# The gated matrix-memory attention of a decoder layer, made one stage on one core

## The edit

`L3_xattn` becomes one stage and joins `FUSED`; `gate_sums` and `memory_norm` go. Semaphores in the six stages before are 47, in the one stage 44.

The two gate weights lie side by side with 16 empty columns between them, so that a job gives 48 rows: input gates in rows 0 to 15, forget gates in 32 to 47. There are two jobs, one per half of the tokens. Softplus, scans and parts go by halves. ACT sums the next weights behind the second half's softplus, and copies the values, two tiles ahead of the loop and six in its first units. POOL masks the queries of batches 0 and 1 at the stage's start; its sets of compared pieces are 5, 2, 4 and 1. The loop over units is the same for PE. DVE does the memory norm of batches 0 to 2 in steps between the weightings (`memory_steps`, a generator: one `yield` a unit), ACT their squares, POOL the products with the norm's scale. The last batch's steps and the final layer norm by halves (`Finish`) come behind the loop. Masked queries of even batches and the weights of units lie in a free part of the weights region (`g.gap`).

```diff
-    L["L3_xattn"] = dict(wi=channel_rows(a["L3_xattn_Wi"]), wf=channel_rows(a["L3_xattn_Wf"]),
-                         bi=few(a["L3_xattn_bi"].reshape(16, 1)), bf=few(a["L3_xattn_bf"].reshape(16, 1)),
+    apart = np.zeros((16, 1), a["L3_xattn_bi"].dtype)
+    L["L3_xattn"] = dict(wif=channel_rows(np.concatenate([a["L3_xattn_Wi"], np.zeros_like(a["L3_xattn_Wi"]),
+                                                          a["L3_xattn_Wf"]], 1)),
+                         bif=few(np.concatenate([a["L3_xattn_bi"].reshape(16, 1), apart,
+                                                 a["L3_xattn_bf"].reshape(16, 1)], 0)),
                          ln=rows(a["L3_xattn_ln_scale"]))
...
-def L3_xattn(g, W):
+def L3_xattn(g, W, weights):
...
+        qm = [g.gap[:, 0:4096].rearrange("p (j c s) -> p j c s", j=8, c=2), sb("mc_qm", [P, 8, 2, S])]
+        w = [g.gap[:, 4096 + 384 * i:4480 + 384 * i].rearrange("p (a b) -> p a b", a=3) for i in range(8)]
...
+            fin = Finish(g, ctx, sems, [], [sc[0], sc[1]])
...
+                nc.gpsimd.memset(v[:, :, :, 16:17], 1.0).then_inc(ones_made, 1)
+                mask_queries(0)
+                mask_queries(1)
+                pool.wait_ge(zeroed, 3)
+                compare(0, 5)
+                mask_queries(2)
+                weigh(0)
+                mask_queries(3)
+                compare(5, 7)
+                weigh(1)
+                compare(7, 11)
+                weigh(2)
+                compare(11, ahead.count)
+                weigh(3)
+                pool.wait_ge(made, ahead.count)
...
+            def gate_products(n):
+                for i in range(6):
+                    last = nc.tensor.matmul(pm[n][0:48, :], wif[:, i, :], (g.XT if i < 2 else g.CT)[:, i % 2, n * 512:n * 512 + 512],
+                                            start=(i == 0), stop=(i == 5))
+                last.then_inc(gates, 1)
+            def turn_gates(n):
+                nc.tensor.wait_ge(a_made, n + 1)
+                nc.tensor.wait_ge(fm_made, n + 1)
+                if n == 1:
+                    nc.tensor.wait_ge(at_made, 1)
+                    nc.tensor.wait_ge(floored, 1)
+                for ps, src in ((po[0], a), (po[1], fm)):
+                    for t in range(4):
+                        last = nc.tensor.transpose(ps[:, 16 * t:16 * t + 16], src[:, n * 512 + t * P:n * 512 + t * P + P],
+                                                   g.ident[0:16, 0:16])
+                    last.then_inc(turned, 1)
+            @block.tensor
+            def _(pe):
+                gate_products(0)
+                gate_products(1)
+                turn_gates(0)
+                pe.wait_ge(gstored, 2)
+                pe.wait_ge(parts_made, 1)
...
+                def store_gates(n):
+                    ts = slice(n * 512, n * 512 + 512)
+                    act.wait_ge(gates, n + 1)
+                    nc.scalar.activation(gx[:, ts], pm[n][0:48, :], ACT.Identity, bias=bias[0:48, :]).then_inc(gstored, 1)
+                    act.wait_ge(gstored, n + 1)
+                    nc.scalar.activation(sp_[:, ts], gx[32:48, ts], ACT.Softplus, scale=-1.0).then_inc(forgets, 1)
...
+                store_gates(0)
+                store_gates(1)
+                act.wait_ge(g.weights_in, ahead.arrived)
+                sum_weights(0, ahead.count)
+                make_floor(0)
+                act.wait_ge(at_made, 2)
+                make_floor(1)
+                act.wait_ge(ctx_in, 16)
+                store_values(0)
+                store_values(1)
+                for u in range(U + 3):
+                    if u < U:
+                        exponents(u)
+                    if u < 6:
+                        store_values(u + 2)
+                    if u >= 3 and (u - 3) % 4 == 3 and u - 3 < U:
+                        store_out((u - 3) // 4)
+                    if u in (33, 49, 65):
+                        square((u - 33) // 16)
+                root(0, slice(0, 3))
+                square(3)
+                root(1, slice(3, 4))
+                fin.root(0)
+                fin.store(0)
+                fin.root(1)
+                fin.store(1)
             @block.vector
             def _(dve):
...
+                def gate_steps(n):
+                    ts = slice(n * 512, n * 512 + 512)
+                    batch = lambda b: slice((2 * n + b) * S, (2 * n + b) * S + S)
+                    dve.wait_ge(forgets, n + 1)
+                    for b in range(2):
+                        nc.vector.tensor_tensor_scan(F[:, batch(b)], one16, sp_[:, batch(b)], 0.0, ALU.mult,
+                                                     ALU.subtract).then_inc(f_made, 1)
+                    dve.wait_ge(f_made, 2 * n + 2)
+                    nc.vector.tensor_tensor(a[:, ts], gx[0:16, ts], F[:, ts], ALU.subtract).then_inc(a_made, 1)
+                    dve.wait_ge(a_made, n + 1)
+                    for b in range(2):
+                        nc.vector.tensor_tensor_scan(M[:, batch(b)], a[:, batch(b)], a[:, batch(b)], -3e38, ALU.max,
+                                                     ALU.max).then_inc(m_made, 1)
+                    dve.wait_ge(m_made, 2 * n + 2)
+                    nc.vector.tensor_tensor(fm[:, ts], F[:, ts], M[:, ts], ALU.add).then_inc(fm_made, 1)
+                    if n == 0:
+                        dve.wait_ge(zeroed, 1)
+                    else:
+                        dve.wait_ge(fm_made, 2)
+                    for j in range(3):
+                        last = nc.vector.tensor_copy(parts[32 * j:32 * j + 16, ts], M[:, ts])
+                        if j < 2:
+                            link(last)
+                            link(nc.vector.tensor_tensor(M[:, ts], M[:, ts], parts[32 * j:32 * j + 16, ts], ALU.subtract))
+                    last.then_inc(parts_made, 1)
+                    dve.wait_ge(turned, 2 * n + 1)
+                    nc.vector.tensor_copy(at[:, 4 * n:4 * n + 4, :], po[0][:, 0:64].rearrange("p (t h) -> p t h", t=4)).then_inc(
...
+                def memory_steps(b):
+                    ts = slice(2 * b, 2 * b + 2)
+                    nb, n2b, hb, mb = nrm[:, ts], nr2[:, ts], h[:, ts], mu[:, ts]
+                    dve.wait_ge(done, 4 * b + 4)
+                    nlink(nc.vector.tensor_scalar(n2b, o[:, ts, :, 16], -1.0, None, ALU.mult))
+                    nlink(nc.vector.tensor_tensor(nb, n2b, o[:, ts, :, 16], ALU.max))
+                    yield
+                    nlink(nc.vector.tensor_tensor(nb, nb, floor[:, ts], ALU.max))
+                    nlink(nc.vector.tensor_scalar(nb, nb, 1e-6, None, ALU.add))
+                    yield
+                    nlink(nc.vector.reciprocal(nb, nb))
+                    yield
+                    dve.wait_ge(v_made, NT)
+                    nlink(nc.vector.tensor_tensor(hb, o[:, ts, :, 0:16], bcast(nb, 16), ALU.mult))
+                    yield
+                    nlink(nc.vector.tensor_reduce(mb, hb, AX.X, ALU.add))
+                    yield
+                    nlink(nc.vector.tensor_scalar(mb, mb, 1 / 16, None, ALU.mult))
+                    yield
+                    nc.vector.tensor_tensor(hb, hb, bcast(mb, 16), ALU.subtract).then_inc(centred, 1)
+                    yield
+                def variance_steps(b):
+                    vb = var[:, 2 * b:2 * b + 2]
+                    dve.wait_ge(squared, b + 1)
+                    nc.vector.tensor_reduce(vb, sq[:], AX.X, ALU.add).then_inc(var_summed, 1)
+                    dve.wait_ge(var_summed, b + 1)
+                    last = nc.vector.tensor_scalar(vb, vb, 1 / 16, 1e-6, ALU.mult, ALU.add)
+                    if b >= 2:
+                        last.then_inc(var_ready, 1)
+                def invert(k, bs):
+                    vb = var[:, 2 * bs.start:2 * bs.stop, :]
+                    dve.wait_ge(rooted, k + 1)
+                    nlink(nc.vector.reciprocal(vb, vb))
+                def result(b):
+                    ts = slice(2 * b, 2 * b + 2)
+                    dve.wait_ge(ln_weighted, b + 1)
+                    nlink(nc.vector.tensor_tensor(h[:, ts], h[:, ts], bcast(var[:, ts], 16), ALU.mult))
+                    nc.vector.tensor_tensor(g.Y[:, ts, :], g.X[:, ts, :], h[:, ts].rearrange("p t h d -> p t (h d)"),
+                                            ALU.add).then_inc(fin.summed, 2)
+                    for t in range(2 * b, 2 * b + 2):
+                        fin.observe(t)
+                gate_steps(0)
+                gate_steps(1)
+                dve.wait_ge(turned, 4)
+                ahead.thresholds(pot[:].rearrange("p t h d -> p (t h d)")[:, 0:ahead.ngroups], ahead_total, link)
+                dve.wait_ge(floored, 2)
+                for i in range(2):
+                    nc.vector.memset(po[i][:, :], 0.0).then_inc(zeroed, 1)
+                steps = iter(())
+                for u in range(U + 6):
+                    if u < U:
+                        dve.wait_ge(exped, 2 * u + 2)
```

(28 more changed lines are left out.)

271 lines of the change are left out of this document (141 added, 130 removed).

## The computation

```python
x = jnp.concatenate([q, k, v], axis=-1)          # q is x, k and v are the context
ig = (x @ Wi + bi).transpose(0, 2, 1)[..., None]
fg = (x @ Wf + bf).transpose(0, 2, 1)[..., None]
log_f = jax.nn.log_sigmoid(fg)
log_f_cum = jnp.concatenate([jnp.zeros((b, nh, 1, 1), q.dtype), jnp.cumsum(log_f, axis=2)], axis=2)
fg_mat = log_f_cum - jnp.transpose(log_f_cum, (0, 1, 3, 2))
log_fg = jnp.where(ltr, fg_mat[:, :, 1:, 1:], -jnp.inf)
log_D = log_fg + jnp.transpose(ig, (0, 1, 3, 2))
max_log_D = jnp.max(log_D, axis=-1, keepdims=True)
D = jnp.exp(log_D - max_log_D)
qk = jnp.einsum('bhsd,bhtd->bhst', qh, kh) / jnp.sqrt(jnp.asarray(dh, q.dtype))
C = qk * D
normalizer = jnp.maximum(jnp.abs(C.sum(-1, keepdims=True)), jnp.exp(-max_log_D))
Cn = C / (normalizer + EPS)
h = jnp.einsum('bhst,bhtd->bhsd', Cn, vh)
mu = h.mean(-1, keepdims=True)
var = ((h - mu) ** 2).mean(-1, keepdims=True)
hn = (h - mu) * jax.lax.rsqrt(var + EPS) * ln_scale
```

## Where the time went without the edit

| what | value |
|---|---|
| median of the runs | 2063.25 us |
| profiled execution, its own time | 2062.26 us |
| its span | 2060.4 us |
| mean granted TensorE clock | 0.867 |
| busy: PE, DVE, ACT, POOL | 80%, 65%, 51%, 28% |
| this sublayer, first gate product to last copy to XT | 1820.3 to 1994.5 us |

### One profiled run, no edit

One profiled execution on the slowest core, in us unless ns is written; L12 is line 12 of the kernel. 1 busy time (PEld: TensorE's weight loads), 2 busy tenths in 40 slices (PEclk: granted clock), 3 DMA queues, 4 the chain that ended last, 5 costly groups with the idle time before them and its releaser, 6 DMA issues. The chain is left out here.

```text
span 2060.4 us, 28503 instructions
## 1 busy us (share of the span) xinstructions
PE 1655.1 (80%) x9533; PEld 1038.3 (50%) x9541; DVE 1342.0 (65%) x2664; ACT 1060.9 (51%) x2192; POOL 576.6 (28%) x466
## 2 busy tenths in 40 slices
PE   7957899999997879998489759875999777458924
PEld 3743566666775536655366447552222334216712
DVE  4767777676764448884577365346999647824467
ACT  2024556555543248894268348425999622515525
POOL 0406342322100018891121000003990000406710
PEclk9989999999999989999789869997555669778959
DMA  4000000000001001110000000007999600020000
GB/s 201 27 1 26 1 1 1 1 1 1 1 1 43 16 22 52 43 50 1 16 2 2 26 1 2 24 1 215 172 181 189 116 21 5 0 82 1 2 0 21
DMA packets 163008, 80.67 MB, mean 39 GB/s; under 512 B 155280, under 2 KB 156432, under 8 KB 161200
## 3 DMA queue, kind: packets, MB, share of 16 engines
q1 hardware_dynamic: 162720, 78.46, 15.9%
q10 hardware_dynamic: 144, 0.39, 0.0%
HBM read 39.44 MB, written 1.11 MB: 20 GB/s over the span
## 5 line engine op out<-in xcount | busy, mean ns | idle before, releaser
L1213 POOL TENSOR_TENSOR ss_u<-dx,b_rows 128x512 f32<-128x512 f32 x128 | 159.1, 1277 | 241.7 <-POOLq L181 225.7
L2034 ACT ACTIVATE qc_p<-qc_s,qc_bias,sq 128x1024 int16<-128x1024 f32 x128 | 154.2, 1204 | 16.5 <-DVE qc_bias L2000 6.4
L1295 DVE TENSOR_TENSOR_SCAN ss_h<-ss_decay,ss_u 128x512 f32<-128x512 f32 x128 | 146.5, 1204 | 24.2 <-PE ss_ht L1253 18.4
L932 ACT ACTIVATE gq_p<-gq_s,gq_bias,gq_rq 128x512 f32<-128x512 f32 x128 | 98.4, 773 | 119.2 <-DVE gq_bias L1002 119.2
L1998 DVE TENSOR_REDUCE qc_mx<-qc_s 128x1 f32<-128x1024 f32 x128 | 155.4, 1214 | 4.8 <-PE qc_s L1933 4.7
L865 POOL TENSOR_TENSOR gq_xw<-gq_x,weights 128x512 f32<-128x512 f32 x48 | 67.8, 1413 | 295.2 <-ACT gq_x L892 294.5
L1933 PE MATMUL qc_s<-kT,qT 64*128 64x512 bf16 x256 | 130.8, 617 | 15.0 <-ACT qc_p L2034 7.3
L1267 PE MATMUL ss_acc<-ss_hc,consts 128*128 128x512 f32 x256 | 130.8, 594 | 0.0
L800 PE MATMUL gq_s<-gq_KT,gq_QT 128*128 128x512 f32 x256 | 121.9, 599 | 3.6 <-ACT gq_p L932 3.6
L822 PE MATMUL gq_o<-gq_pT,gq_V 128*128 128x256 f32 x512 | 121.2, 379 | 1.4 <-DVE gq_pT L1036 1.4
L999 DVE TENSOR_REDUCE gq_mx<-gq_s 128x1 f32<-128x512 f32 x128 | 88.2, 691 | 43.9 <-PE gq_s L800 43.5
(11 more groups left out here) (579 smaller groups left out, 4121.9 us busy)
## 6 DMA issues: line engine op xcount, KB each, us to landing
b_rows<-b_rows SPq DMA_DIRECT2D x16, 512.0 KB, 3.7
weights<-in_weights SPq DMA_DIRECT2D x1, 6152.0 KB, 17.9
weights<-in_weights SPq DMA_DIRECT2D x1, 5248.0 KB, 16.7
weights<-in_weights SPq DMA_DIRECT2D x1, 3072.0 KB, 10.6
weights<-in_weights SPq DMA_DIRECT2D x1, 2156.0 KB, 7.4
qc_pT<-qc_p SPq DMA_TRANSPOSE x128, 3.3
weights<-in_weights SPq DMA_DIRECT2D x1, 1410.0 KB, 9.1
weights<-in_weights SPq DMA_DIRECT2D x1, 1282.0 KB, 6.3
```

The lines of the kernel that those rows point to most:

```text
L932: nc.scalar.activation(pr[c % 2][:, t, :], sc[t][:, :], ACT.Exp, bias=bias[:, c, t:t + 1], scale=rq[b % 2][:, t, u:u + 1], accum_out=sm[:, ...
L1213: nc.gpsimd.tensor_tensor(u_in[i % 3][:, :], dx[:, m, hf * HT:hf * HT + HT], rows.rows[c % 2][:, n % rows.NEACH, :], ALU.mult).then_inc(in ...
L1295: nc.vector.tensor_tensor_scan(h[group % 2][:, m, :], decay[i % 2][:].rearrange("p b t -> p (b t)"), u_in[i % 3][:, :], 0.0, ALU.mult, ALU ...
L2034: nc.scalar.activation(pi[i % R][:, :], sc[i % 3][:, :], ACT.Exp, bias=bias[:, i:i + 1], scale=sq[:, t, h:h + 1], accum_out=sm[:, i:i + 1] ...
```

## Measured

Change in run time: -1.1%.

The changed kernel takes 2045.6 us, the median of six runs (2042.06 to 2047.35), beside 2065.68 us for the kernel before on the same chip (eleven runs, 2062.21 to 2071.05): a ratio of 0.9898, 95% interval 0.9883 to 0.9914. It is about 20 us faster. The forecast was 29.6 us. Laid on the 2063.25 us from which it starts, the ratio of 0.9898 gives 2042.2 us: inside the stated range of 2027 to 2045, outside the forecast's own range of 2028 to 2038.

What follows compares the result with a forecast made beforehand. Gate products on PE, then a cross-engine chain, PE in the loop and a DVE chain in the tail bound it; 21.15 − 0.5 + 12.15 − 3.2 = 29.6 us less than 2063.25 gives 2033.6 us, range 2027 to 2045.

Steps and rivals of the forecast that it cites:

- rival 1: Loop and tail: uncovered DVE steps meet POOL's products and PE waits; 6.6 us in the loop, 2040 us, at worst 2045; chance 0.18.
- Loop: Loop over 64 units: PE's work unchanged, memory norm steps fit DVE's idle time; 87.2 us plus 0.5 for contention.
- Front: From first gate product to first scores: scores at 1849.45 instead of 1870.60, 21.15 us less.
- what is late next: Front: ACT's sums of the next layer's weights, ending at 1844.1, decide when PE's total and the first scores start.
- DVE's gates 0.6 us behind: Front: DVE's gate chain was said to trail ACT's weight sums by 0.6 us.
- Shortening the gates would give nothing: Front: with ACT's sums the late item, shortening the gates further was said to gain nothing.
- Tail: From the last weighting's end to the last copy to XT: 24.55 us instead of 36.7, 12.15 us less.
- Normalising, 3.2, both halves back to back: Tail, final layer norm: 2.67 us for eight tiles and twice 0.25, 3.2 us in all.
- The contention term, 0.4: Tail: norm weighting of the last batch beside DVE, taken as 0.4 us.
- The tail's upper bound of 29: Tail: 29 us if four of the products are slowed by 1.1 us by contention.
- Stage end: End of the sublayer's stage: clearing 44 semaphores takes 4.1 us, 3.2 us more than before, between 1.9 and 3.5.
- Nothing outside this sublayer changes: Rest of the kernel: no time change, only 49 KB more of this sublayer's weights, loaded long ahead.

Runs made afterwards that it cites:

- filler in the feed-forward: Changed kernel with four edits (root, comparisons, floor, total) plus 10 and 20 matmuls with unread results in the feed-forward's first two tiles: 2039.27 us; with the tail's too, 2034.76 us.
- the root first: Changed kernel with two ScalarE lines exchanged in the tail, the second half's root ahead of the first half's copies of XT: 2038.8 us, ratio 0.9863 to the kernel before.

## Afterwards

### Why the prediction was right, and where not

**The range held by luck.** It was widened to 2045 us for rival 1, 6.6 us in the loop, and these didn't come. The measured time filled that room for the most part with terms that no rival names, a queue in the tail and the clock behind the sublayer. (The low ends named for the forecast's own range, 1.8 + 0.1 + 1.7, lead to 2030 and not to 2028.) Of the signs of being wrong one showed: an addition of 512 columns at 1.68 us.

**Loop: right, in mechanism and size.** 87.65 for 87.7, and undoing the steps showed 0.55 us for the assumed 0.5. Rival 1 falls for the loop. In part that is because GpSimd stood idle beside three of the six products; the three beside it were 0.9 us longer together, in a loop that is 0.55 longer.

**Front: right to 0.95 us; a step was missing.** The sums of ACT, "what is late next", did end where I put them (23.8 us). But I had the total start with them, and "DVE's gates 0.6 us behind" were in fact two things. One is a wait in the order of PE: turns(1) needs the first half's floor, which ACT makes behind all twelve sums; I read ACT's queue for the sums and not for what stands behind them. The other is POOL's masks beside the gates, which put 1.1 us on DVE. I had priced contention in the loop and tail only, and moved 16 mask instructions beside a DVE chain at no cost. The early floor alone shortens the front by 0.3 us, and then DVE's cast is what the total waits for. "Shortening the gates would give nothing" holds for the gates alone; with the floor early they are next, and no run shortens both.

**Tail: the mechanism right, the sum short by 3.4 us.** The chain went as predicted up to the reciprocal (3.71 for 3.65), as did the last batch's steps and the variances. "Normalising, 3.2, both halves back to back" is the step that failed: ACT has root(0), store(0), root(1), store(1), so the second half waits 2.75 us for copies that wait for PE; exchanging two lines returned 2.53. The contention term, 0.4, should have been 1.1 us for the addition beside POOL's last subtraction; moving the comparisons returned 1.0. The tail's upper bound of 29 held both, but it was set for four slowed products and not for a wait in ACT's queue.

**Stage end: right.** 3.96 us for 4.1, against 0.89 (3.67 in three of the variants). I had added 0.083 us for each of 16 semaphores to the 2.80 of 28.

**Outside the sublayer: a term that I set at nothing.** "Nothing outside this sublayer changes" holds for the code and not for PE's clock. From the quantisation to the end, two profiles of before show 65.0 and 65.15 us. Nine of the changed kernel and variants without filler in the feed-forward show 65.44 once, 67.35 to 67.65 seven times and 70.29 once. The starts of DVE's additions tell where. The first comes 25.1 us after the quantisation's first instruction in before and 26.2 in the variants with 67.35 to 67.65, where the sixth is 1.3 to 1.4 us behind before's; behind it they lose another 1.0 to 1.3. In the changed kernel the first comes at 27.3, the sixth is 3.9 us behind, and 1.3 more go at the end. The same matmuls at half clock are what is longer there: the last sixteen took 2.09 us in both profiles of before and in the variant with 65.44, 2.98 to 3.48 in the other eight. So the clock is the cause of the loss. Why it falls is open. Before, PE turned X for the layer norm shortly ahead, in one run, and the clock was 0.73 in the first 5 us of the quantisation; in the changed kernel the turns come in two bursts with a wait between, then a stage end of 4 us, and the clock is 0.50 in the same 5 us. But PE's work in them takes 1.4 us either way, and the root first, with one burst, has 0.50 there too and then 65.44. That the change makes the loss likelier rests on two profiles of before against nine; whether it is the bursts, the longer stage end or the phase at which the stretch begins was not separated.

So of the 29.6 us, 4.2 were lost in the sublayer (0.95 + 3.4 − 0.15), some 2.5 to 5.3 behind it. That gives 20 to 23, beside 20.1 by the medians. The spans of the six runs of the changed kernel, 2040.2 to 2045.6 us, speak for the larger loss. With a first product at 1820.3 or 1825.66 us, 149.65 us for the sublayer and 70.3 behind it, a span would be 2040.3 or 2045.6 us, and five of the six lie within 0.6 of one of these. With 67.5 us behind it would be 2037.5, which none has, or 2042.8. That is an estimate, since only one of the six was profiled.

### What to carry to other kernels

When a chain is split in two halves, read each engine's queue for what half 1 stands behind: here a root behind a copy cost 2.5 us, and a floor behind twelve sums some tenths, that no busy time shows. Price contention wherever work of GpSimd is moved beside a chain of VectorE, not only where it already lay. Put no more on an engine at its limit in the hope of a gap: first look whether it is idle there. And when an edit shortens one stretch, look whether the next one, with the same code, got longer.

### What the runs showed of the hardware

Contention has a price by instruction. Beside POOL's tensor-scalar masks, which read one SBUF tile, DVE's pair of scans took 1.71 us for 1.25 and a difference of 512 columns 1.00 for 0.68; the masks took 6.53 us for eight where 5.39 without. Beside POOL's tensor-tensor, the addition took 1.68 us for 0.69. Which engine pays hung on which began first: two pairs of the same instructions in before, with DVE 0.03 us behind POOL and 0.04 ahead of it.

```profile
160.07 1.26 POOL L871 TENSOR_TENSOR gq_sin<-gq_xw,sin 128x512 f32<-128x512 f32 x1
160.10 1.78 DVE L963 TENSOR_TENSOR gq_cos<-gq_xw,cos 128x512 f32<-128x512 f32 x1 [3.42 <-POOL gq_xw L865]
...
201.30 0.69 DVE L963 TENSOR_TENSOR gq_cos<-gq_xw,cos 128x512 f32<-128x512 f32 x1
201.34 1.78 POOL L871 TENSOR_TENSOR gq_sin<-gq_xw,sin 128x512 f32<-128x512 f32 x1 [0.43 <-DVE gq_rot L978]
```

The row on which I leaned, a DVE product unharmed beside POOL's tensor-scalar, lay beside it for 0.39 of its 0.69 us only, and it was no rule: the masks slowed DVE, and a product beside a comparison's tensor-scalar took 1.00 us in the loop. The Trainium skill ("GPSIMD Engine Reference", section "Key points") has contention with VectorE instructions of two SBUF inputs and sets no condition on what GpSimd runs. Here the trace agrees with it for these rows, but not for each: in the tail, the product at 1947.17 lay wholly beside the tensor-scalar of 1946.30 and took 0.69.

TensorE's two levels, 1.2 and 2.4 GHz, go with 5 us of this kernel from run to run with the same code ahead: in the profiles with a clock of 0.83 in the window 100 to 150 the first gate product came at 1819.6 to 1820.9 (once 1823.3), in those with 0.80 at 1825.1 to 1825.9 (once, in before, 1828.9). A medians' difference of 3 us could not be read without the stretches.
